# Decoder layer on eight cores: the first two blocks' codes as int32 over SyncE's queue, the other two pieces of group 0 centered on ScalarE

## The chip, the cores and the metric

One Trainium2 chip. The same program runs on all 8 cores, each on its own four of the 32 sequences, with no exchange between them. The time is the device time of the slowest core, in microseconds.

## What is computed

A decoder layer on x (32 sequences, 64 tokens, width 512): causal self-attention with 32 query and 8 key/value heads of 128, weights as int32 codes 0 to 15 with a scale per 128 rows; a channel attention against a context; a feed-forward part with ternary weights. A layer norm follows each. The change touches only the weights of the first projections:

```python
def _dequant(codes, scales):
    w = codes.astype(jnp.float32) - 8.0
    return w * jnp.repeat(scales, GS, axis=0)
q = hidden_states @ _dequant(q_codes, q_scales)
k = hidden_states @ _dequant(k_codes, k_scales)
v = hidden_states @ _dequant(v_codes, v_scales)
x = _layernorm(x + _L0_attn_ref(x, ...), axis=-1)
```

## The kernel before

The work goes by the eight key/value heads g, here called groups. A group's projection weights are six blocks of 4 x 128 columns (four query heads, K, V). The codes stand in HBM as int32. GpSimd's `load_qkv(g)` (L390 to L394) loads them with a DMA that casts to f16; groups 0 and 1 come in three pieces of two blocks each, the others whole. VectorE's `center` (L619 to L623) subtracts 8 from a piece in place and counts `centered`.

x is loaded transposed in two halves on SyncE's queue (L363, L364). ScalarE copies each half to f16 (`xh`, L488), VectorE makes the remainder (`xl`, L628). TensorE keeps busy on zeros for 11 matmuls (L845), then projects.

"project" (L861, L862) works in units of half a block: 2 chunks of 128 rows, each times xh and xl, four matmuls. Unit 2n is block n's first half and needs xl's first half; unit 2n + 1 needs the second. A unit writes one of three banks (`ring`), so unit n waits until VectorE has read unit n - 3 (`free_bank`). Chunks are scaled separately: ScalarE's "scale" (L505) multiplies chunk 0 by its scales ("scale n" below is that of block n), then VectorE adds chunks 1, 2 and 3 with three instructions (L661), called the first, second and third sum. The third ends the block (`block_sum`).

Then come the rotary products with `table` (on GpSimd "cross_q", on VectorE "cos_q" and others), half swaps on ScalarE (L533), scores, softmax, values, and the output product with weights scaled by `s_rows`. These are scales that the first steps split into two f16 parts (`s_top` L491, `s_unit` L492, `s16` L494, L412), send to HBM (L366) and load back spread over the partitions (L373).

Each engine's order comes from a table of numbers, `AT` and `ONCE` (L73 to L106): `order(...)` sorts the steps of an engine by `BEGIN[g]` plus the step's number. The numbers only set the order; an engine runs its steps in that order and waits on semaphores. Each DMA counts 16 on its semaphore when it has landed.

```python
steps = [(BEGIN[g] + at, name, g, i) for name in names if name in AT for g in range(NKV) for i, at in enumerate(AT[name])]
steps += [(ONCE[name], name, 0, 0) for name in names if name in ONCE]
return [step[1:] for step in sorted(steps)]
```

ScalarE begins with five loads on its own queue (L482 to L485): the output scales, the projection scales, `table`, `ident` and `mask32`. The step "mask" (L508 to L512) makes three constants of the last two.

Of the kernel before, what the change touches and what calls it, by code (L numbers as in the profile page):

```python
# [29 lines left out]
F32 = mybir.dt.float32  # L30
F16 = mybir.dt.float16
BF16 = mybir.dt.bfloat16
ALU = mybir.AluOpType
# [19 lines left out]
PIECE = 2  # L53
# [52 lines left out]
ONCE = {"residual_0": 90.00, "residual_1": 122.00, "mask": 1.56, "context": 793.36, "context_turned": 959.65, "context_low": 858.63, "context_turned_low": 902.04}  # L106
# [66 lines left out]
def decoder_layer(nc, w_qkv, w_out, s_qkv, s_out, s_parts, x_t, ctx_nat, ctx_tr, w_ffn, a_gate, a_up, a_down,  # L173
                  table_d, mask_d, ident_d, out_d):
    with ExitStack() as ctx:
        def sb(name, shape, dt):
            return ctx.enter_context(nc.sbuf_tensor(name, shape, dt))
# [4 lines left out]
        def sem(name):  # L182
            return ctx.enter_context(nc.semaphore(name))
# [66 lines left out]
        r2 = sb("r2", [P, TILES, HID], F32)  # L250
        x1h, x1l = (a[:].rearrange("p k c -> p (k c)").rearrange("p (t f) -> p t f", t=TILES) for a in (xh, xl))
# [26 lines left out]
        const_in, scale_in, s32_in = sem("const_in"), sem("scale_in"), sem("s32_in")  # L278
        ctx_in, ctx_turned_in, small_in = sem("ctx_in"), sem("ctx_turned_in"), sem("small_in")
# [78 lines left out]

        block = ctx.enter_context(nc.Block())

        @block.sync
        def _(sp):
            for arrived, ks in zip(x_in, X_HALVES):  # L363
                sp.dma_start(x32[:, ks, :], x_t[:, ks, :]).then_inc(arrived, 16)  # L364
# [24 lines left out]
        def _(pool):  # L389
            def load_qkv(g):  # L390
                width = QKV_W // len(w_in[g])
                for i, arrived in enumerate(w_in[g]):
                    cols = slice(i * width, (i + 1) * width)
                    pool.dma_start(w[:, g, cols], w_qkv[g, :, cols]).then_inc(arrived, 16)  # L394
# [18 lines left out]
            for what, g, i in order("load", "cross_q", "finish_q", "normalise", "context_low", "context_turned_low"):  # L413
# [6 lines left out]
                elif what == "cross_q":  # L420
                    pool.wait_ge(block_sum, BLOCKS * g + QUERY[2 * i + 1] + 1)
                    if g == 0:
                        pool.wait_ge(const_in, 48)
# [57 lines left out]
        def _(act):  # L481
            act.dma_start(s32[:], s_out).then_inc(s32_in, 16)  # L482
            act.dma_start(sc_qkv[:], s_qkv).then_inc(scale_in, 16)
            for dst, src in ((table, table_d), (ident, ident_d), (mask32, mask_d)):
                act.dma_start(dst[:], src).then_inc(const_in, 16)  # L485
            for arrived, ks in zip(x_in, X_HALVES):
                act.wait_ge(arrived, 16)
                nc.scalar.activation(xh[:, ks, :], x32[:, ks, :], ACT.Copy).then_inc(xh_ready, 1)  # L488

            act.wait_ge(s32_in, 16)  # L490
            nc.scalar.activation(s_top[:], s32[:], ACT.Copy, scale=S_UNIT).then_inc(s_top_ready, 1)  # L491
            nc.scalar.activation(s_unit[:], s32[:], ACT.Copy, scale=S_UNIT).then_inc(s_top_ready, 1)  # L492
# [3 lines left out]
            for what, g, i in order("scale", "center_out", "mask", "exp", "swap_q", "swap_k", "copy_v", "copy_p", "split_high", "context",  # L496
                                    "context_turned"):
                par = g % 2
                if what == "scale":

                    n = BLOCKS * g + i
                    if n >= 3:
# [3 lines left out]
                                         scale=sc_qkv[:, g, i, 0:1]).then_inc(act_scaled, 1)  # L506
                elif what == "mask":
                    act.wait_ge(const_in, 48)  # L508
# [109 lines left out]
        def _(dve):  # L618
# [7 lines left out]
            for n, ks in enumerate(X_HALVES):  # L626
                dve.wait_ge(xh_ready, n + 1)
                nc.vector.tensor_tensor(xl[:, ks, :], x32[:, ks, :], xh[:, ks, :], ALU.subtract).then_inc(xl_ready, 1)  # L628
            dve.wait_ge(scale_in, 16)
            for what, g, i in order("center", "sum", "scale_low", "scale_high", "cross_k", "cos_k", "cos_q",  # L630
                                    "finish_k", "top", "inverse", "split_low"):
                par = g % 2
                if what == "center":
                    center(g, i)
# [39 lines left out]
                elif what in ("cross_k", "cos_k"):  # L674
                    dve.wait_ge(block_sum, BLOCKS * g + K + 1)
                    if g == 0:
                        dve.wait_ge(const_in, 48)
# [8 lines left out]
                elif what == "cos_q":  # L686
                    dve.wait_ge(block_sum, BLOCKS * g + QUERY[2 * i + 1] + 1)
                    if g == 0:
                        dve.wait_ge(const_in, 48)
# [145 lines left out]
        def _(pe):  # L835
# [14 lines left out]
            for what, g, i in order("project", "scores", "turn_v", "turn_p", "values", "output", "residual_0", "residual_1"):  # L850
                par = g % 2
                if what == "project":
                    block_i, half = i // 2, i % 2
                    pe.wait_ge(centered, PIECES * g + block_i // PIECE + 1)
# [46 lines left out]
                elif what == "turn_v":  # L901
                    pe.wait_ge(block_sum, BLOCKS * g + V + 1)
                    pe.wait_ge(exp_ready, 2 * g + 2)
                    if g == 0:
                        pe.wait_ge(const_in, 48)
# [234 lines left out]
```

## Time and profile before

| | |
|---|---|
| median of 3 runs | 214.49 us (214.45 to 215.43) |
| the execution that was profiled | 215.74 us |
| its span on core 7, the slowest | 213.9 us |
| spans of the 8 cores | 209.1 to 213.9 us |
| TensorE busy in matmuls | 184.8 us, 86% of the span |
| VectorE busy | 167.8 us, 78% |
| ScalarE busy | 139.6 us, 65% |
| GpSimd busy | 87.2 us, 41% |

The span runs from the first to the last instruction of a core; the execution's time has some 2 us more around it. Times in the rows count from the span's start. PE is TensorE, DVE VectorE, ACT ScalarE, POOL GpSimd, SP SyncE; a q behind the name is the engine's sequencer, which issues DMAs. PEclk is the granted share of TensorE's clock of 2.4 GHz.

### The profile page before, as it was taken

Reading aid. Unit: us, or ns where it says so; the run is one execution under the profiler, and the core shown is the slowest. Engines: PE = TensorE matmul, PEld = TensorE weight load, DVE = VectorE, ACT = ScalarE, POOL = GpSimd, SP = SyncE. Lnnn points to the kernel's source line nnn. Section 1 sums busy time; section 2 is a strip of 40 time slices with the busy share of each in tenths; the row PEclk is TensorE's granted clock in tenths of the full one; section 3 lists DMA queues with packets and bytes.
Section 4 is the critical chain, followed back from the end, with each engine's and each line's share of the span. In section 5 each row is a group of like instructions: output and inputs, shape, how many; then the busy total and the mean of one; then the engine's idle time right before and its main releaser. Section 6 shows DMA issues by size and latency. Waiting matters only on the chain.

```text
span 213.9 us, 4581 instructions; the slowest of 8 cores (209.1 to 213.9 us)
## 1 busy us (share of the span) xinstructions
PE 184.8 (86%) x1544; PEld 126.2 (59%) x1544; DVE 167.8 (78%) x368; ACT 139.6 (65%) x369; POOL 87.2 (41%) x99
## 2 busy tenths in 40 slices
PE   7187776879999999999999979999699888999970
PEld 2055564656856766767667546444377776787840
DVE  0369989999999999999999985426898986443384
ACT  3426669789699598697795995741699974433420
POOL 8306264272473462552634543127478731000002
PEclk9979999999999999999999996799999999999997
DMA  5999999999799999999992710004999950000002
GB/s 121 164 176 165 170 162 234 151 233 184 137 136 179 182 183 159 190 253 170 209 171 61 139 62 0 0 3 64 148 152 152 193 111 0 3 0 3 0 3 98
DMA packets 7942, 26.32 MB, mean 123 GB/s; under 512 B 1168, under 2 KB 1616, under 8 KB 7920
## 3 DMA queue, kind: packets, MB, share of 16 engines
q0 software_dynamic: 3744, 14.81, 42.9%
q1 hardware_dynamic: 3552, 10.83, 23.1%
q10 hardware_dynamic: 624, 0.39, 0.9%
q8 instruction: 13, 0.21, 0.4%
q14 instruction: 9, 0.07, 0.1%
HBM read 40.25 MB, written 0.59 MB: 191 GB/s over the span
## 4 chain that ended last, share of the span: by engine, by line
PE 71%; DVE 9%; ACT 7%; issue 6%; DMA 4%; POOL 1%; POOLq 0%; DVEq 0%; ACTq 0%
PE ring L861 10%; PE ring L862 9%; PE ps_s L897 7%; PE acc L882 6%; PE acc L883 6%; PE acc L884 6%; DMA w<-in_w_qkv 4%; PE ps_o L926 3%; PE acc L1021 2%; PE acc L994 2%; ACT prob L524 2%; PE ring L972 2%; PE acc L1022 2%; PE ring L1013 2%; PE ring L1012 2%
## 5 line engine op out<-in xcount | busy, mean ns | idle before, releaser
L861 PE MATMUL ring<-xh,w 128*128 128x256 f16 x192 | 46.0, 277 | 13.8 <-issue 8.5
L661 DVE SCALAR_TENSOR_TENSOR part<-ring,sc_qkv,part 128x256 f32<-128x256 f32 x96 | 45.1, 476 | 3.1 <-ACT part L505 2.3
L862 PE MATMUL ring<-xl,w 128*128 128x256 f16 x192 | 46.0, 277 | 0.0
L505 ACT ACTIVATE part<-ring,sc_qkv 128x256 f32<-128x256 f32 x48 | 23.2, 484 | 25.8 <-PE ring L862 25.6
L430 POOL TENSOR_TENSOR q_rot<-q_rot,q_sw 128x512 f32<-128x512 f32 x16 | 20.9, 1306 | 39.2 <-ACT q_sw L533 29.8
L861 PEld LDWEIGHTS ring<-xh,w 128*128 128x128 f16 x192 | 19.4, 101 | 27.6 <-issue 18.8
L354 POOL TENSOR_TENSOR q_js<-q_all,table 128x512 f32<-128x512 f32 x16 | 20.3, 1270 | 24.2 <-DVE q_all L661 23.5
L882 PE MATMUL acc<-wo,oh 128*128 128x512 f16 x64 | 25.3, 395 | 0.1
L883 PE MATMUL acc<-wo_low,oh 128*128 128x512 f16 x64 | 25.3, 395 | 0.0
L884 PE MATMUL acc<-wo,ol 128*128 128x512 f16 x64 | 25.2, 394 | 0.0
L524 ACT ACTIVATE prob<-ps_s,top 128x64 f32<-128x64 f32 x64 | 19.4, 331 | 2.7 <-DVE top L701 2.6
L533 ACT ACTIVATE q_sw<-q_js 64x512 f32<-64x512 f32 x32 | 20.2, 630 | 0.9
L862 PEld LDWEIGHTS ring<-xl,w 128*128 128x128 f16 x192 | 19.0, 99 | 2.5
L452 POOL TENSOR_TENSOR rstd<-meanvar,minus_half 128x1 f32<-128x1 f32 x6 | 3.9, 644 | 38.0 <-DVE meanvar L723 38.0
L606 ACT ACTIVATE pn<-ring,ag 128x128 f32<-128x128 f32 (+1 forms) x20 | 7.6, 379 | 16.0 <-PE ring L1013 16.0
L897 PEld LDWEIGHTS ps_s<-k_rot,q_rot 128*128 128x128 f32 x128 | 16.4, 200 | 0.3
L897 PE MATMUL ps_s<-k_rot,q_rot 128*128 128x64 f32 x128 | 16.0, 281 | 0.0
L545 ACT ACTIVATE wo<-wo 128x2048 f16<-128x2048 f16 x8 | 15.6, 1952 | 0.0
L661 DVE SCALAR_TENSOR_TENSOR q_all<-ring,sc_qkv,part 128x256 f32<-128x256 f32 x32 | 15.2, 475 | 0.1
L524 ACT ACTIVATION_READ_ACCUMULATOR prob<-ps_s,top 128x1 f32 x64 | 14.3, 224 | 0.0
L1013 PE MATMUL ring<-xl,w 128*128 128x128 f16 (+1 forms) x80 | 11.8, 224 | 0.0
L1012 PE MATMUL ring<-xh,w 128*128 128x128 f16 (+1 forms) x80 | 11.8, 224 | 0.0
(143 smaller groups left out, 461.4 us busy)
## 6 DMA issues: line engine op xcount, KB each, us to landing
s_rows<-s_parts SPq DMA_DIRECT2D x8, 1024.0 KB, 18.6
w<-in_w_qkv POOLq DMA_DIRECT2D x6, 768.0 KB, 16.1
wo<-in_w_out POOLq DMA_DIRECT2D x8, 512.0 KB, 18.5
w<-in_w_ffn POOLq DMA_DIRECT2D x5, 768.0 KB, 18.3
w<-in_w_qkv POOLq DMA_DIRECT2D x6, 256.0 KB, 12.0
x<-in_x_t SPq DMA_DIRECT2D x2, 256.0 KB, 4.8
x<-in_ctx_nat SPq DMA_DIRECT2D x1, 512.0 KB, 19.5
ct<-in_ctx_tr SPq DMA_DIRECT2D x1, 512.0 KB, 23.3
```

What stands on the lines that cost most here:

```text
L354: return engine.tensor_tensor(out.rearrange("p s h q -> p h s q"), q_all[:, par, 2 * pair:2 * pair + 2, :].rearrange("p h (s q) -> p h s q ...
L430: nc.gpsimd.tensor_tensor(q_rot[:, par, i], q_rot[:, par, i], q_sw[:, i], ALU.add).then_inc(q_final, 1)
L505: nc.scalar.activation(part[:, n % 3, 0, :], ring[2 * n % RING][:, 0:TOK], ACT.Copy, scale=sc_qkv[:, g, i, 0:1]).then_inc(act_scaled, 1)
L524: ins = nc.scalar.activation(prob[:, par, n, :], ps_s[:, n * SEQ:(n + 1) * SEQ], ACT.Exp, bias=top[:, par, n:n + 1], accum_out=total[:, pa ...
L533: nc.scalar.activation(q_sw[upper:upper + HALF, i], q_js[lower:lower + HALF, i], ACT.Copy).then_inc(q_swapped[i], 1)
L661: nc.vector.scalar_tensor_tensor(out, ring[(2 * n + c // 2) % RING][:, c % 2 * TOK:(c % 2 + 1) * TOK], sc_qkv[:, g, block_i, c:c + 1], par ...
L861: nc.tensor.matmul(out, lhs, by_sequence(xh[:, c, :]), start=True, stop=False)
L862: m = nc.tensor.matmul(out, lhs, by_sequence(xl[:, c, :]), start=False, stop=True)
L882: nc.tensor.matmul(acc[j][:], oh[:, par, j, h, :], high, start=False, stop=False)
L883: nc.tensor.matmul(acc[j][:], oh[:, par, j, h, :], low, start=False, stop=False)
L884: ins = nc.tensor.matmul(acc[j][:], ol[:, par, j, h, :], high, start=False, stop=end)
L897: ins = nc.tensor.matmul(ps_s[:, n * SEQ:(n + 1) * SEQ], q_rot[:, par, pair, s].rearrange("p h q -> p (h q)"), k_rot[:, par, s * SEQ:(s + ...
```

## The change

The first piece of group 0, blocks 0 and 1, is no longer loaded by GpSimd. SyncE loads each of the two blocks as plain int32 (128 x 512, 256 KB) into a buffer that stands idle at that time (`codes`, a view of `r2`), one behind each half of x. VectorE centers a block out of `codes` into `w` right behind the remainder of that half of x, and waits for the codes there, ahead of every sum. Pieces 1 and 2 of group 0 are still loaded by GpSimd, now as its first two, and ScalarE centers them: "center_1" and "center_2", whose numbers stand between the scales. VectorE's own centers begin with group 1. `ident` and `mask32` are loaded on SyncE's queue behind the codes; `table` stays on ScalarE's, with a semaphore of its own. "mask" moves behind scale 3. ScalarE converts `s_top` between the two halves of x. The waits of TensorE on centered weights follow.

```diff
-ONCE = {"residual_0": 90.00, "residual_1": 122.00, "mask": 1.56, ...
+ONCE = {"center_1": -30.00, "center_2": -5.00, "residual_0": 90.00, "residual_1": 122.00, "mask": 10.5, ...
...
+        codes = r2[:].rearrange("p t f -> p (t f)").bitcast(I32)
...
+        def block_cols(i):
+            return slice(i * BLOCK_W, (i + 1) * BLOCK_W)
...
-            for arrived, ks in zip(x_in, X_HALVES):
-                sp.dma_start(x32[:, ks, :], x_t[:, ks, :]).then_inc(arrived, 16)
+            for i, ks in enumerate(X_HALVES):
+                sp.dma_start(x32[:, ks, :], x_t[:, ks, :]).then_inc(x_in[i], 16)
+                sp.dma_start(codes[:, block_cols(i)], w_qkv[0, :, block_cols(i)]).then_inc(codes_in[i], 16)
+            for dst, src in ((ident, ident_d), (mask32, mask_d)):
+                sp.dma_start(dst[:], src).then_inc(const_in, 16)
...
                 for i, arrived in enumerate(w_in[g]):
+                    if g == 0 and i == 0:
+                        continue
...
-            for dst, src in ((table, table_d), (ident, ident_d), (mask32, mask_d)):
-                act.dma_start(dst[:], src).then_inc(const_in, 16)
-            for arrived, ks in zip(x_in, X_HALVES):
-                act.wait_ge(arrived, 16)
+            act.dma_start(table[:], table_d).then_inc(table_in, 16)
+
+            def x_high(i):
+                ks = X_HALVES[i]
+                act.wait_ge(x_in[i], 16)
                 nc.scalar.activation(xh[:, ks, :], x32[:, ks, :], ACT.Copy).then_inc(xh_ready, 1)
 
+            x_high(0)
             act.wait_ge(s32_in, 16)
             nc.scalar.activation(s_top[:], s32[:], ACT.Copy, scale=S_UNIT).then_inc(s_top_ready, 1)
+            x_high(1)
             nc.scalar.activation(s_unit[:], s32[:], ACT.Copy, scale=S_UNIT).then_inc(s_top_ready, 1)
...
+                elif what in ("center_1", "center_2"):
+                    piece = 1 + int(what == "center_2")
+                    act.wait_ge(w_in[0][piece], 16)
+                    cols = slice(piece * PIECE * BLOCK_W, (piece + 1) * PIECE * BLOCK_W)
+                    nc.scalar.activation(w[:, 0, cols], w[:, 0, cols], ACT.Copy, bias=-8.0).then_inc(centered_by_act, 1)
...
                 nc.vector.tensor_tensor(xl[:, ks, :], x32[:, ks, :], xh[:, ks, :], ALU.subtract).then_inc(xl_ready, 1)
+                dve.wait_ge(codes_in[n], 16)
+                nc.vector.tensor_scalar(w[:, 0, block_cols(n)], codes[:, block_cols(n)], -8.0, None,
+                                        ALU.add).then_inc(first_centered, 1)
...
-                    center(g, i)
+                    if g >= 1:
+                        center(g, i)
...
-                    pe.wait_ge(centered, PIECES * g + block_i // PIECE + 1)
+                    if g >= 1:
+                        pe.wait_ge(centered, PIECES * (g - 1) + block_i // PIECE + 1)
+                    elif block_i < PIECE:
+                        pe.wait_ge(first_centered, block_i + 1)
+                    else:
+                        pe.wait_ge(centered_by_act, block_i // PIECE)
```

ScalarE from the last step of the scale split to scales 4 and 5, before (L505 is a scale, L533 a swap):

```order
L494 ACTIVATE s<-s_top 32x512
L505 ACTIVATE part<-ring,sc_qkv 128x256 x3
L509 ACTIVATE identb<-ident 128x128
L510 ACTIVATE ident_unit<-ident 128x128
L511 ACTIVATE mask<-mask 128x512
L505 ACTIVATE part<-ring,sc_qkv 128x256
L533 ACTIVATE q_sw<-q_js 64x512 x2
L505 ACTIVATE part<-ring,sc_qkv 128x256 x3
```

And with the change (L520 is a scale, L526 a center, L553 a swap):

```order
L509 ACTIVATE s<-s_top 32x512
L520 ACTIVATE part<-ring,sc_qkv 128x256
L526 ACTIVATE w<-w 128x1024
L520 ACTIVATE part<-ring,sc_qkv 128x256 x2
L526 ACTIVATE w<-w 128x1024
L520 ACTIVATE part<-ring,sc_qkv 128x256
L529 ACTIVATE identb<-ident 128x128
L530 ACTIVATE ident_unit<-ident 128x128
L531 ACTIVATE mask<-mask 128x512
L553 ACTIVATE q_sw<-q_js 64x512 x2
L520 ACTIVATE part<-ring,sc_qkv 128x256 x3
```

A center has come in behind scale 0 and another behind scale 2, and the mask's three steps have gone behind scale 3.

VectorE from its first instruction to block 0's end, before (L622 is a center, L661 a sum):

```order
L625 MEMSET idle 128x256
L628 TENSOR_TENSOR xl<-x,xh 128x512 x2
L622 TENSOR_SCALAR w<-w 128x1024
L661 SCALAR_TENSOR_TENSOR part<-ring,sc_qkv,part 128x256
L622 TENSOR_SCALAR w<-w 128x1024
L661 SCALAR_TENSOR_TENSOR part<-ring,sc_qkv,part 128x256 x2
L661 SCALAR_TENSOR_TENSOR q_all<-ring,sc_qkv,part 128x256
L661 SCALAR_TENSOR_TENSOR part<-ring,sc_qkv,part 128x256
L622 TENSOR_SCALAR w<-w 128x1024
```

And with the change (L650 is the center out of the int32 codes, whose buffer r2 reads as r, L685 a sum):

```order
L645 MEMSET idle 128x256
L648 TENSOR_TENSOR xl<-x,xh 128x512
L650 TENSOR_SCALAR w<-r 128x512
L648 TENSOR_TENSOR xl<-x,xh 128x512
L650 TENSOR_SCALAR w<-r 128x512
L685 SCALAR_TENSOR_TENSOR part<-ring,sc_qkv,part 128x256 x3
L685 SCALAR_TENSOR_TENSOR q_all<-ring,sc_qkv,part 128x256
L685 SCALAR_TENSOR_TENSOR part<-ring,sc_qkv,part 128x256
```

Both int32 centers stand ahead of the first sum; the f16 centers among the sums of group 0 are gone.

## Rows read from the trace of the kernel before

**Rows 1.** The cores: span and mean granted clock

```profile
core 7: 213.9 us, clock 0.971
```

**Rows 2.** Timeline of the start: start us, us, engine line op, idle before

```profile
0.74 0.85 SPq L364 DMA_DIRECT2D x<-in_x_t  x2
1.25 3.37 POOL L394 DMA_DIRECT2D w<-in_w_qkv  x6 [0.80 <-POOLq L1123]
1.65 0.45 ACTq L485 DMA_DIRECT2D table<-in_table_d  x1
```

**Rows 3.** The DMA view's issues: count, KB each, us to landing

```profile
table<-in_table_d ACTq DMA_DIRECT2D x1, 128.0 KB, 8.2
mask<-in_mask_d ACTq DMA_DIRECT2D x1, 32.0 KB, 11.7
```

**Rows 4.** Tile w, landings, windows 1.6:2.0 (pieces 0, 1) and 2.3:2.6 (1, 2)

```profile
DMA to landing us min/median/max: 8.6/9.3/10.1
...
DMA to landing us min/median/max: 10.1/10.8/11.5
```

**Rows 5.** Tile x, landings, window 1.1:1.4, both halves

```profile
DMA to landing us min/median/max: 3.3/4.8/6.2
```

**Rows 6.** Stretches: each engine's busy us, PEclk, DMA share, GB/s

```profile
2.00:4.00 2.00, 2.00 (x6) 0.76 (x5) 0.00 (x0) 0.82 (x1) 2.00 (x4) 1.00 0.91 250
10.00:13.00 3.00, 2.38 (x12) 1.70 (x13) 1.29 (x4) 0.48 (x1) 0.27 (x1) 0.53 1.04 155
```

**Rows 7.** Timeline, first center, first matmul, first matmul of unit 2

```profile
9.95 0.61 DVE L622 TENSOR_SCALAR w<-w 128x1024 f16<-128x1024 f16 x1 [1.22 <-DMA w<-in_w_qkv]
10.62 0.40 PE L861 MATMUL ring<-xh,w 128*128 128x256 f16 x1 [4.55 <-DVE w L622]
12.30 0.42 PE L861 MATMUL ring<-xh,w 128*128 128x256 f16 x1
```

**Rows 8.** Line L622, all centers on VectorE: ns min/median/max

```profile
L622 DVE TENSOR_SCALAR w<-w x24: 414/417/611, 9.9 to 114.7; 128x1024 f16<-128x1024 f16 x24
```

**Rows 9.** Timeline, scale 1, block 1's first sum, unit 4, scale 2

```profile
13.40 0.48 ACT L505 ACTIVATE part<-ring,sc_qkv 128x256 f32<-128x256 f32 x1 [1.17 <-PE ring L862]
13.91 0.48 DVE L661 SCALAR_TENSOR_TENSOR part<-ring,sc_qkv,part 128x256 f32<-128x256 f32 x1 [0.43 <-ACT part L505]
14.88 0.27 PE L861 MATMUL ring<-xh,w 128*128 128x256 f16 x1 [0.93 <-issue]
15.52 0.48 ACT L505 ACTIVATE part<-ring,sc_qkv 128x256 f32<-128x256 f32 x1 [1.65 <-PE ring L862]
```

**Rows 10.** Timeline, scale 4 and the sum on it

```profile
18.61 0.48 ACT L505 ACTIVATE part<-ring,sc_qkv 128x256 f32<-128x256 f32 x1
19.38 0.99 DVE L661 SCALAR_TENSOR_TENSOR part<-ring,sc_qkv,part 128x256 f32<-128x256 f32 x2
```

**Rows 11.** Line L515, a Copy over 128 x 1024 on ScalarE

```profile
L515 ACT ACTIVATE ch<-x x1: 1062/1062/1062, 128.7 to 128.7; 128x1024 f16<-128x1024 f32 x1
```

**Rows 12.** Stretches, VectorE in group 0 and 1

```profile
16.00:28.80 12.80, 9.99 (x79) 7.61 (x80) 12.52 (x30) 7.88 (x17) 6.72 (x6) 1.00 1.00 166
```

**Rows 13.** Timelines of core 0, then core 1: first cosine, a row maximum

```profile
15.91 0.68 DVE L354 TENSOR_TENSOR q_rot<-q_all,table 128x512 f32<-128x512 f32 x1
101.01 0.68 DVE L701 TENSOR_REDUCE top<-ps_s 128x8 f32<-128x512 f32 x1
18.60 0.68 DVE L354 TENSOR_TENSOR q_rot<-q_all,table 128x512 f32<-128x512 f32 x1
103.70 0.68 DVE L701 TENSOR_REDUCE top<-ps_s 128x8 f32<-128x512 f32 x1
```

**Rows 14.** The scales s_rows for g = 0: issue, landing, first reader

```profile
17.00 1.16 SPq L373 DMA_DIRECT2D s_rows<-s_parts  x2
DMA to landing us min/median/max: 19.0/19.0/19.0
37.55 1.22 DVE L669 TENSOR_TENSOR wo_low<-wo,s_rows 128x2048 f16<-128x2048 f16 x1
```

More of the change, by code:

```diff
@@ L30 @@
 F32 = mybir.dt.float32
+I32 = mybir.dt.int32
 F16 = mybir.dt.float16
@@ L105 @@
 BEGIN = (0.00, 96.30, 195.20, 293.42, 391.70, 489.90, 588.23, 686.58)
-ONCE = {"residual_0": 90.00, "residual_1": 122.00, "mask": 1.56, "context": 793.36, "context_turned": 959.65, "context_low": 858.63, "context_turned_low": 902.04}
+ONCE = {"center_1": -30.00, "center_2": -5.00, "residual_0": 90.00, "residual_1": 122.00, "mask": 10.5, "context": 793.36, "context_turned": 959.65, "context_low": 858.63, "context_turned_low": 902.04}
 def order(*names):
@@ L278, in decoder_layer @@
         const_in, scale_in, s32_in = sem("const_in"), sem("scale_in"), sem("s32_in")
+        table_in, codes_in, first_centered = sem("table_in"), [sem("codes_in0"), sem("codes_in1")], sem("first_centered")
+        centered_by_act = sem("centered_by_act")
         ctx_in, ctx_turned_in, small_in = sem("ctx_in"), sem("ctx_turned_in"), sem("small_in")
@@ L422, in _ @@
                     if g == 0:
-                        pool.wait_ge(const_in, 48)
+                        pool.wait_ge(table_in, 16)
                     if g >= 1:
@@ L495, in _ @@
             act.wait_ge(scale_in, 16)
-            for what, g, i in order("scale", "center_out", "mask", "exp", "swap_q", "swap_k", "copy_v", "copy_p", "split_high", "context",
+            for what, g, i in order("scale", "center_1", "center_2", "center_out", "mask", "exp", "swap_q", "swap_k", "copy_v", "copy_p", "split_high", "context",
                                     "context_turned"):
@@ L506, in _ @@
                                          scale=sc_qkv[:, g, i, 0:1]).then_inc(act_scaled, 1)
+                elif what in ("center_1", "center_2"):
[3 more added lines that the diff above has]
+                    nc.scalar.activation(w[:, 0, cols], w[:, 0, cols], ACT.Copy, bias=-8.0).then_inc(centered_by_act, 1)
                 elif what == "mask":
-                    act.wait_ge(const_in, 48)
+                    act.wait_ge(const_in, 32)
                     nc.scalar.activation(identb[:], ident[:], ACT.Copy)
@@ L676, in _ @@
                     if g == 0:
-                        dve.wait_ge(const_in, 48)
+                        dve.wait_ge(table_in, 16)
                     m, out, done = (1, k_js[:], k_crossed) if what == "cross_k" else (0, k_rot[:, par], k_rotated)
@@ L688, in _ @@
                     if g == 0:
-                        dve.wait_ge(const_in, 48)
+                        dve.wait_ge(table_in, 16)
                     if g >= 2:
@@ L904, in _ @@
                     if g == 0:
-                        pe.wait_ge(const_in, 48)
+                        pe.wait_ge(const_in, 32)
                     for t in range(TILES):
```

## The prediction

> **What bounds the kernel now.** I read the span first, then the waits and the chain that ended last at the start of the program, then the DMA landings there. The slowest core spans 213.9 us [rows 1]; the execution that was profiled took 215.74 us, 1.25 above the median of 214.49, so I work with differences and add them to the median. TensorE cannot project before the first two blocks' codes are there. SyncE's two x halves are issued from 0.74 us and GpSimd's six pieces of codes from 1.25 to 4.6 [rows 2], but the first piece, blocks 0 and 1, lands at 1.25 + 8.6 = 9.85 us [rows 4], VectorE centers it at 9.95 and the first matmul starts at 10.62 [rows 7]. From 10 to 13 us TensorE is granted 0.53 of its clock, mostly its lower level [rows 6], after having stood idle. Then VectorE's sums lead: block 1's first sum starts at 13.91, block 0's third follows it and frees the bank for block 2, whose first unit starts at 14.88 and is scaled by ScalarE at 15.52 [rows 9]. From 16 to 28.8 us VectorE is busy for 12.52 of 12.80 us [rows 12]: whatever delays it there delays all that follows. That a shift of the start is carried on shows between two cores: the first cosine product starts at 15.91 on core 0 and 18.60 on core 1, and the row maximum of g = 5 at 101.01 and 103.70, both times 2.69 apart [rows 13].
>
> **The landing of block 1's codes** is the term everything hangs on. Block 0's codes now come second in SyncE's queue and block 1's fourth, behind both halves of x. What is saved: GpSimd's queue has one piece less. Nothing less is read: two int32 loads of 256 KB read what the casting piece read (512 KB, written as 256). SyncE's first two transfers landed at 0.74 + 3.3 = 4.0 and 1.2 + 6.2 = 7.4 us [rows 2, 5]. How the queues share: ScalarE's table, ident and mask are small (128, 64 and 32 KB), yet the table, issued at 1.65, took 8.2 us and landed at 9.85, with piece 0; the mask, issued two places later, took 11.7 us and so landed after 13.35, beside piece 2 (issued at 2.4, two steps of 0.56 after 1.25, plus 11.5 = 13.9) [rows 2 to 4]. Small transfers in another queue thus advanced step for step with GpSimd's pieces, not ahead. If SyncE's do so too, block 1's codes complete when all that was moved by piece 2's landing has been moved again, less ident and mask (96 KB), which now stand behind them, 0.4 us at one piece's 512 KB read per 2 us (piece 1 landed at 1.8 + 10.1 = 11.9, piece 2 at 13.9) [rows 4]: 13.5 us. The other end: SyncE's queue goes wholly ahead, and 512 KB follow the 7.4 us at the 250 GB/s of 2 to 4 us [rows 6], 9.4 us. The middle is 11.5. I take **12.4**, nearer the step-for-step end, since table and mask show that twice, and short of it, since SyncE's queue is already moving when GpSimd's first piece starts.
>
> "Each SDMA engine round-robins between the queue rows it has work for, at *packet* granularity", says the Trainium skill (DMA: Bandwidth & Descriptors, section on queues, rings and completion order); its rules for kernel authors add that spreading transfers over issuing engines brings no bandwidth. The landings of table and mask agree with it, and by the rule alone the change would cost what the 13.5 us give, 1.1 us more than I forecast.
>
> **The path from there, by core 7's steps.** Landing to VectorE 0.10 (9.85 to 9.95), 12.5. The int32 center over 128 x 512 is nowhere in the trace: between 0.42 (the median of the f16 centers of 128 x 1024 [rows 8]) and the 0.61 that the first of them took [rows 7]; I take 0.55, and 0.06 to TensorE, 13.1. Unit 2 at the lower clock to ScalarE 1.10 (12.30 to 13.40), 14.2. Scale to block 1's first sum 0.51 (13.40 to 13.91), 14.7; over block 0's third sum and the freed bank to unit 4 0.97 (13.91 to 14.88), 15.7; unit to ScalarE at the higher clock 0.64, 16.35 [rows 7, 9]. Before this was 15.52: **+0.8 us**. If the clock is still low for unit 4, add 0.46 (1.10 less 0.64). TensorE has now run two units in scraps at about 8 and 11 us with idle time between, so a later rise is possible.
>
> **Centering on ScalarE.** Center 1 stands between scale 0 and scale 1. Its piece is GpSimd's first and lands near 10 us, and scale 1 has to wait for block 1's codes longer, so center 1 is covered by that wait; without cover it would cost its own length. Center 2 stands between scales 2 and 3, where ScalarE had no gap: from scale 2 at 15.52 to scale 4 at 18.61 it is full with scale, three mask preparations and two swaps [rows 9, 10]. A 128 x 1024 Copy takes 1.06 us [rows 11], some 0.97 from start to start. Scale 4 then starts at 16.35 + 3.09 + 0.97 = 20.4, and the sum on it at 20.4 + 0.51 = 20.9; before, 19.38, of which 0.26 was slack (18.61 + 0.51 = 19.12). So the center adds 0.97 - 0.26 = **+0.7 us**. Its bounds: 0, should VectorE be late by itself, and 1.06.
>
> **What VectorE is rid of** brings nothing: center 1 stood in the wait for scale 1, and center 2 in the wait for scale 2, which ends at 15.52 + 0.51 = 16.03 [rows 9]. If that cover were gone, they would give back 0.42 us each [rows 8]. Two issues fewer on ScalarE bring its table load forward by about 0.9 us (0.45 each, as the table's [rows 2]), on no path, as x's second half and the codes end later. **The scales of the output weights**: the split now has its second conversion behind x's second half, so s_parts and s_rows leave perhaps 2.5 us later; s_rows lands at 17.00 + 19.0 = 36.0 and is read at 37.55 [rows 14]. With the reader 1.5 us later, 0.5 us of slack is left. The added waits on table_in and const_in are for transfers that land before 14 us and are read after 17.
>
> **Sum:** 0.8 + 0.7 = +1.5 us on the slowest core, all of it before the full stretch of VectorE, so carried to the end: 214.49 + 1.5 = **216.0 us**, against the profiled execution 215.74 + 1.5 = 217.2.
>
> **Rivals.** (a) *Partial precedence.* SyncE's descriptors are queued before GpSimd's first packets move, and block 1's codes land between 9.8 and 11.9. Break-even is 12.4 - 1.5 = 10.9 us. For it: x's first half and most of block 0's codes go before GpSimd's queue moves. Against: SyncE's second transfer had 6.2 us to landing already when only two were queued. Time 213.4 to 215.6, middle 214.5. (b) *The other side:* SyncE's queue is served first and block 1's codes land at 9.4. Then ScalarE's center 1 leads: its piece lands near 9.9, center 1 ends by 11.0, block 1's first sum starts at 11.5, scale 2 at 11.5 + 0.97 + 0.64 = 13.1, 2.4 us earlier than now; less the 0.7 of center 2, -1.7 us: 212.8. It decides from a landing below 9.8 us. Against it stand table and mask. (c) *Both worse:* a landing at 13.5 us and the low clock for unit 4, 1.1 + 0.46 more: 217.6; part of the forecast's own range. (d) *The scales' loads become a wait* of VectorE at 39 us; a fraction of a microsecond, within the range.
>
> **Chances.** A difference of 0.5%, 1.07 us, is what a measurement can tell from none. The forecast with (c) and (d), above +1.07, 0.52; (a), 0.28; (b) with landings below 9.8, 0.20. The range reaches from (b)'s 212.8 to (c)'s 217.6. The likeliest case by itself is 215.6 to 217.6.
>
> **What would show it.** In the changed profile: block 1's codes landing near 12.4 us, its center on VectorE after 12; scale 2 at about 16.3; ScalarE without a gap from scale 2 to scale 4, scale 4 near 20.4, and the sum on it waiting for ScalarE; VectorE's full stretch begun 1.5 us later and all later steps as before. Wrong if block 1's center starts before 10.9, or if the first cosine product is earlier than 17.9 on core 7, or if scale 4's sum does not wait.

## The result: 218.25 us, slower by 1.5%

The changed kernel takes 218.25 us at the median of four executions, against 214.75 us before on the same chip; 217.6 was the upper end of the forecast's range. The profiled execution, at 221.02 us, was in the slow state that some executions of any kernel fall into (so was e4's profiled one), and such executions are left out of all ratios and mean spans. The other three (217.56 to 218.81) give a ratio of 1.0148 with an interval of 1.0096 to 1.0200, +3.2 us where +1.5 was forecast. Where single cores of the profiled execution are read, they are cores 5 and 7, not core 1, its slowest.

The time is set by the slowest core; what the change does to a core shows in the mean of all eight spans. That mean goes from 211.2 us (56 executions before, on three chips) to 215.1 (three of the change), +3.9. The slowest core stood 1.6 us above the mean before and 1.0 in those three.

### The profile after

The cores, span and mean granted clock (before: core 7, 213.9 us [rows 1]):

```profile
core 5: 216.1 us, clock 0.960
core 7: 215.3 us, clock 0.950
```

Block 1's codes, which read as r, from issue to landing, first on core 7, then on core 5 (before, the first piece [rows 4]):

```profile
core 7 of [0, 1, 2, 3, 4, 5, 6, 7], span 215.3 us
...
L372 SPq DMA_DIRECT2D r<-in_w_qkv x1: 429/429/429, 2.1 to 2.1; - x1
...
DMA to landing us min/median/max: 10.6/10.6/10.6
...
core 5 of [0, 1, 2, 3, 4, 5, 6, 7], span 216.1 us
...
DMA to landing us min/median/max: 12.6/12.6/12.6
```

Issued at 2.11 us, they land at 12.7 us on core 7 and 14.7 on core 5. Over the eight cores it is 12.7 to 14.7, mean 13.7; the first piece before landed at 7.8 to 9.85, mean 8.8. Core 7, the latest before, is the earliest here. That is a matter of the execution: in e2 below, whose first loads are those of before, core 7's piece lands at 8.45 us. The second half of x waits in the same queue: on core 7 it lands at 10.7 us instead of 7.4.

VectorE on core 7, timeline: the second int32 center, block 1's first sum, the first cosine product, the sum on scale 4 (before [rows 7, 9, 10]; cosine 17.86):

```profile
12.75 0.63 DVE L650 TENSOR_SCALAR w<-r 128x512 f16<-128x512 int32 x1 [0.68 <-DMA r<-in_w_qkv]
...
15.02 0.48 DVE L685 SCALAR_TENSOR_TENSOR part<-ring,sc_qkv,part 128x256 f32<-128x256 f32 x1 [0.73 <-ACT part L520]
...
19.73 0.68 DVE L358 TENSOR_TENSOR q_rot<-q_all,table 128x512 f32<-128x512 f32 x1
...
22.05 1.00 DVE L685 SCALAR_TENSOR_TENSOR part<-ring,sc_qkv,part 128x256 f32<-128x256 f32 x2 [0.73 <-ACT part L520]
```

ScalarE on core 7, timeline: center 1, scales 1 and 2, center 2, scale 3, and scale 4 behind mask and swaps (before [rows 9, 10]):

```profile
12.65 1.04 ACT L526 ACTIVATE w<-w 128x1024 f16<-128x1024 f16 x1
14.51 0.47 ACT L520 ACTIVATE part<-ring,sc_qkv 128x256 f32<-128x256 f32 x1 [0.82 <-PE ring L891]
17.05 0.48 ACT L520 ACTIVATE part<-ring,sc_qkv 128x256 f32<-128x256 f32 x1 [2.06 <-PE ring L891]
17.42 1.05 ACT L526 ACTIVATE w<-w 128x1024 f16<-128x1024 f16 x1
18.81 0.48 ACT L520 ACTIVATE part<-ring,sc_qkv 128x256 f32<-128x256 f32 x1 [0.34 <-PE ring L891]
...
21.54 1.06 ACT L520 ACTIVATE part<-ring,sc_qkv 128x256 f32<-128x256 f32 x2
```

Stretches of core 7: busy us of PE, PEld, DVE, ACT, POOL, then PEclk, DMA share, GB/s (before [rows 6]):

```profile
10.00:13.00 3.00, 0.78 (x4) 0.43 (x4) 0.94 (x2) 2.28 (x5) 1.05 (x1) 0.50 1.02 194
13.00:17.00 4.00, 3.12 (x15) 1.76 (x14) 3.01 (x7) 1.17 (x2) 0.21 (x2) 0.50 1.09 176
17.00:20.00 3.00, 3.00 (x17) 2.09 (x15) 2.13 (x5) 2.61 (x6) 1.15 (x1) 0.51 1.11 196
20.00:24.00 4.00, 2.64 (x22) 1.97 (x20) 3.17 (x8) 2.42 (x5) 2.35 (x2) 1.00 1.01 154
```

The reader is to see two things. TensorE holds its lower level of 1.2 GHz until 20 us, through all of the first four blocks; before, core 7 was granted 0.93 of 2.4 GHz between 13 and 17. And TensorE had little to do before it: 0.78 of 3 us. The lower clock lengthens scale 1 to scale 2 from 2.12 to 2.54 us (13.40 to 15.52; 14.51 to 17.05), and makes scale 3 wait 0.34 us for TensorE, a gap in ScalarE's full stretch.

The same path on core 5, VectorE: before, the first center, the first sum of block 0, the sum on scale 4, row maxima of g = 0 and g = 5; then the same points after, from the second int32 center.

```profile
9.35 1.20 DVE L622 TENSOR_SCALAR w<-w 128x1024 f16<-128x1024 f16 x1 [0.63 <-DMA w<-in_w_qkv]
...
19.36 1.00 DVE L661 SCALAR_TENSOR_TENSOR part<-ring,sc_qkv,part 128x256 f32<-128x256 f32 x2
...
29.70 0.69 DVE L701 TENSOR_REDUCE top<-ps_s 128x8 f32<-128x512 f32 x1 [0.86 <-PE ps_s L897]
...
103.79 0.68 DVE L701 TENSOR_REDUCE top<-ps_s 128x8 f32<-128x512 f32 x1
```

```profile
14.69 0.63 DVE L650 TENSOR_SCALAR w<-r 128x512 f16<-128x512 int32 x1 [0.68 <-DMA r<-in_w_qkv]
...
23.99 1.00 DVE L685 SCALAR_TENSOR_TENSOR part<-ring,sc_qkv,part 128x256 f32<-128x256 f32 x2 [0.73 <-ACT part L520]
...
34.47 0.69 DVE L725 TENSOR_REDUCE top<-ps_s 128x8 f32<-128x512 f32 x1 [0.86 <-PE ps_s L926]
...
107.83 0.69 DVE L725 TENSOR_REDUCE top<-ps_s 128x8 f32<-128x512 f32 x1
```

Core 5 is later by 4.63 us at the sum on scale 4, by 4.77 at the first row maximum and by 4.04 at that of g = 5. Core 7 is later by 2.67, 2.82 (29.71 to 32.53) and 4.00 (103.09 to 107.09). So the two cores differ twice: up to the first row maximum, and again behind it. The second difference is another stretch at the lower clock, in group 1. Core 7, the same two microseconds before and after, and VectorE's wait that follows:

```profile
38.00:40.00 2.00, 1.06 (x8) 0.61 (x8) 2.00 (x5) 1.90 (x5) 1.37 (x1) 1.00 0.98 151
...
38.00:40.00 2.00, 2.00 (x11) 1.56 (x11) 1.72 (x5) 0.96 (x3) 0.00 (x0) 0.50 0.99 145
...
40.31 0.48 DVE L685 SCALAR_TENSOR_TENSOR part<-ring,sc_qkv,part 128x256 f32<-128x256 f32 x1 [0.59 <-ACT part L520]
```

Core 5 is the reverse: it had such a stretch before (0.69 granted from 33 to 37 us, the same wait of 0.59 at 37.48) and has none after. Before, cores 4, 5 and 6 show it; after, all but cores 5 and 6. In the mean over the cores it adds only some 0.3 us: +4.3 at the first row maximum, +4.6 at that of g = 5.

Why core 7, the slowest before, did not show the cost to come is in a stretch far behind, on core 7 before:

```profile
129.00:137.00 8.00, 8.00 (x31) 4.48 (x31) 3.05 (x6) 5.04 (x18) 3.16 (x2) 0.57 0.00 0
```

From g = 5's row maximum to its end, core 7 took 213.9 - 103.1 = 110.8 us before, and core 5 212.3 - 103.8 = 108.5, with a clock of 1.00 in that stretch; the eight cores' mean is 108.8. After, core 7 takes 215.3 - 107.1 = 108.2. So some 2.3 us of the slowest core's time before came from behind the groups, which is why core 7's span grew by 1.5 us only although its g = 5 came 4.0 later.

### The profile page after: what moved, and what is told of

Same layout as the page of the kernel before. It is cut to its first block, busy times and chain, and to the rows that moved or that the text cites. A ratio compares the mean times of both kernels' runs of the same rounds, so it can differ in the third digit from the quotient of the medians.

```text
span 219.1 us, 4583 instructions; the slowest of 8 cores (214.7 to 219.1 us)
## 1 busy us (share of the span) xinstructions
PE 187.2 (85%) x1544; PEld 128.1 (58%) x1544; DVE 167.9 (77%) x367; ACT 141.4 (65%) x371; POOL 86.5 (39%) x98
## 4 chain that ended last, share of the span: by engine, by line
PE 70%; ACT 8%; DVE 7%; issue 6%; DMA 6%; POOL 1%; SPq 1%; POOLq 0%; ACTq 0%; DVEq 0%
PE ring L890 10%; PE ring L891 9%; PE ps_s L926 7%; DMA r<-in_w_qkv 6%; PE acc L911 6%; PE acc L913 5%; PE acc L912 5%; PE ps_o L955 3%; PE acc L1050 2%; PE acc L1023 2%; PE ring L1001 2%; ACT prob L544 2%; PE acc L1051 2%; PE ring L1042 2%; PE ring L1041 2%
## 5 line engine op out<-in xcount | busy, mean ns | idle before, releaser
L890 PE MATMUL ring<-xh,w 128*128 128x256 f16 x192 | 48.4, 287 | 16.6 <-issue 8.0
L891 PE MATMUL ring<-xl,w 128*128 128x256 f16 x192 | 48.4, 287 | 0.0
L685 DVE SCALAR_TENSOR_TENSOR part<-ring,sc_qkv,part 128x256 f32<-128x256 f32 x96 | 45.1, 476 | 3.9 <-ACT part L520 3.2
L520 ACT ACTIVATE part<-ring,sc_qkv 128x256 f32<-128x256 f32 x48 | 23.1, 482 | 25.6 <-PE ring L891 25.3
L890 PEld LDWEIGHTS ring<-xh,w 128*128 128x128 f16 x192 | 20.0, 104 | 30.7 <-issue 22.2
L358 POOL TENSOR_TENSOR q_js<-q_all,table 128x512 f32<-128x512 f32 x16 | 20.3, 1269 | 23.1 <-DVE q_all L685 22.4
L891 PEld LDWEIGHTS ring<-xl,w 128*128 128x128 f16 x192 | 19.6, 102 | 3.1
L553 ACT ACTIVATE q_sw<-q_js 64x512 f32<-64x512 f32 x32 | 20.2, 630 | 0.9
L685 DVE SCALAR_TENSOR_TENSOR q_all<-ring,sc_qkv,part 128x256 f32<-128x256 f32 x32 | 15.1, 473 | 0.2
L544 ACT ACTIVATION_READ_ACCUMULATOR prob<-ps_s,top 128x1 f32 x64 | 14.4, 225 | 0.0
```

What stands on the lines that cost most here:

```text
L358: return engine.tensor_tensor(out.rearrange("p s h q -> p h s q"), q_all[:, par, 2 * pair:2 * pair + 2, :].rearrange("p h (s q) -> p h s q ...
L520: nc.scalar.activation(part[:, n % 3, 0, :], ring[2 * n % RING][:, 0:TOK], ACT.Copy, scale=sc_qkv[:, g, i, 0:1]).then_inc(act_scaled, 1)
L544: ins = nc.scalar.activation(prob[:, par, n, :], ps_s[:, n * SEQ:(n + 1) * SEQ], ACT.Exp, bias=top[:, par, n:n + 1], accum_out=total[:, pa ...
L553: nc.scalar.activation(q_sw[upper:upper + HALF, i], q_js[lower:lower + HALF, i], ACT.Copy).then_inc(q_swapped[i], 1)
L685: nc.vector.scalar_tensor_tensor(out, ring[(2 * n + c // 2) % RING][:, c % 2 * TOK:(c % 2 + 1) * TOK], sc_qkv[:, g, block_i, c:c + 1], par ...
L890: nc.tensor.matmul(out, lhs, by_sequence(xh[:, c, :]), start=True, stop=False)
```

## The experiments

The first column of numbers is the median time, then the ratio to the kernel before with its 95% interval, then the mean span of the eight cores. The last two are worked out from one trace of each kernel, all eight cores: where the codes of block 1 land, and the mean start of the first row maximum, where VectorE first reads the scores of g = 0. The experiments ran on three chips, each beside the kernel before, so two kernels are compared by their ratios, not their medians; the mean span before is 211.2 us on each of the three.

| kernel | us | ratio | mean span | codes of block 1 | first row maximum |
|---|---|---|---|---|---|
| before | 214.6 | | 211.2 | 7.8 to 9.85 | 28.96 |
| the change | 218.25 | 1.0148 (1.0096 to 1.0200) | 215.1 | 12.7 to 14.7 | 33.30 |
| e1, loads alone | 217.62 | 1.0136 (1.0103 to 1.0170) | 214.1 | 12.4 to 14.4 | 32.03 |
| e2, ScalarE's centers alone | 215.45 | 1.0046 (1.0020 to 1.0071) | 212.0 | as before | 30.04 |
| e3, GpSimd held | 220.03 | 1.0268 (1.0221 to 1.0314) | 215.9 | 7.0 to 9.8 | 32.85 |
| e4, x before codes | 219.41 | 1.0179 (1.0126 to 1.0233) | 215.2 | 12.7 to 14.3 | 32.49 |
| e5, clock held in the change | 220.82 | 1.0270 (1.0232 to 1.0308) | 216.5 | as the change | 33.99 |
| e6, clock held before | 214.09 | 0.9967 (0.9942 to 0.9992) | 210.6 | as before | 28.26 |
| e7, first piece by block | 214.46 | 0.9974 (0.9951 to 0.9996) | 211.2 | 8.9 to 10.8 | 28.73 |
| e8, constants later | 224.76 | 1.0457 (1.0428 to 1.0485) | 220.4 | 7.6 to 9.5 | 38.90 |
| e9, first piece third | 220.03 | 1.0255 (1.0200 to 1.0309) | 215.8 | 12.3 to 15.0 | 33.29 |
| e10, e7 and held clock | 214.78 | 1.0019 (0.9988 to 1.0050) | 211.0 | 8.5 to 10.7 | 28.58 |
| e11, e1 and a wait | 219.98 | 1.0261 (1.0200 to 1.0322) | 215.5 | 7.6 to 9.8 | 29.60 |
| e12, short hold | 219.33 | 1.0211 (1.0149 to 1.0273) | 215.0 | as the change | 32.83 |

**e1** is the change with VectorE's centers and the mask where they were:

```diff
-ONCE = {"center_1": -30.00, "center_2": -5.00, ... "mask": 10.5, ...
+ONCE = {... "mask": 1.56, ...
-                    if g >= 1:
+                    if g >= 1 or i >= 1:
                         center(g, i)
```

> The changed kernel with its loads and int32 centers, but pieces 1 and 2 of group 0 centered on VectorE again, at their old places, and the mask step at its old place. Theory A (the late landing of block 1's codes costs most, ScalarE's centers 0.7 to 1 us): 2.2 to 2.7 us above before; block 1's codes land at 12.5 to 15 us as with the change; ScalarE's gap between scale 2 and scale 4 is 1 us shorter than with the change. Rival B (ScalarE's centers cost most): within 0.7 us of before.

Measured +1.36%, 2.9 us, and +2.9 in the mean span: the loads alone carry three quarters of the change's 3.9. The lower clock comes with them. ScalarE on core 1, scales 1, 2 and 4:

```profile
15.68 0.47 ACT L520 ACTIVATE part<-ring,sc_qkv 128x256 f32<-128x256 f32 x1 [1.77 <-PE ring L891]
18.21 0.47 ACT L520 ACTIVATE part<-ring,sc_qkv 128x256 f32<-128x256 f32 x1 [2.06 <-PE ring L891]
...
21.79 0.47 ACT L520 ACTIVATE part<-ring,sc_qkv 128x256 f32<-128x256 f32 x1
```

The step from scale 1 to 2 is 2.53 as in the change, from 2 to 4 it is 3.58 where the change has 4.49: the 0.9 between them are ScalarE's center. The mean span is 1.0 us below the change's (214.1, 215.1); the two ratios cannot be told apart.

**e2** is the reverse, before with ScalarE's two centers and its late mask (TensorE's waits follow):

```diff
+ONCE = {"center_1": -30.00, "center_2": -5.00, ... "mask": 10.5, ...
+                elif what in ("center_1", "center_2"):
+                    ...
+                    nc.scalar.activation(w[:, 0, cols], w[:, 0, cols], ACT.Copy, bias=-8.0).then_inc(centered_by_act, 1)
...
-                    center(g, i)
+                    if g >= 1 or i == 0:
+                        center(g, i)
```

> The kernel before with its loads, and pieces 1 and 2 of group 0 centered on ScalarE and the mask step behind scale 3, as in the change. Theory A: 0.7 to 1.0 us above before; scale 2 starts where it did, scale 4 about 1.0 us later, the sum on it waits for it. Rival B (ScalarE's centers cost most of the 3 us): 2 to 3 us above before. Rival C (VectorE's relief pays for them): no difference.

Measured +0.46%, 1.0 us, and +0.8 in the mean span. ScalarE on core 7, scale 2, the center, scale 4; and VectorE's sum on it:

```profile
14.26 0.47 ACT L506 ACTIVATE part<-ring,sc_qkv 128x256 f32<-128x256 f32 x1 [2.00 <-PE ring L874]
14.63 1.05 ACT L512 ACTIVATE w<-w 128x1024 f16<-128x1024 f16 x1
...
18.29 0.48 ACT L506 ACTIVATE part<-ring,sc_qkv 128x256 f32<-128x256 f32 x1
...
18.80 1.00 DVE L668 SCALAR_TENSOR_TENSOR part<-ring,sc_qkv,part 128x256 f32<-128x256 f32 x2 [0.60 <-ACT part L506]
```

Scale 2 to scale 4 takes 4.03 instead of 3.09 us, and VectorE, which came without a wait before, waits 0.60. The step 3.09 + 0.97 of the prediction is there to 0.03.

**e3** keeps GpSimd's loads back until block 1's codes are there:

```diff
+            pool.wait_ge(codes_in[1], 16)
             load_qkv(0)
```

> The changed kernel, but GpSimd issues none of its loads before block 1's codes have landed. Theory A (the queues share the DMA engines step for step): block 1's codes land at 9 to 10 us instead of 12.5 to 14.7, their center follows within 0.2 us. Rival D (SyncE's queue is slow by itself, four transfers of 256 KB and their issue): they land after 12 us here too. The time says little, since pieces 1 and 2 come at 14 to 16 us then; I expect it within 1.5 us of the change.

Core 7, us from the issue of block 1's codes at 2.1 to their landing, and the center out of them:

```profile
DMA to landing us min/median/max: 7.1/7.1/7.1
...
9.53 0.42 DVE L651 TENSOR_SCALAR w<-r 128x512 f16<-128x512 int32 x1
```

Alone, SyncE's queue of four lands block 1's codes at 9.2 us on core 7, not 12.7, so GpSimd's traffic is what delays it: the queues share. Pieces 1 and 2 now land at 11.6 to 15.5 and 12.8 to 18.2 us, and ScalarE's center 1, which stands ahead of scale 1, waits for its piece: scale 1 starts at 14.88 in the mean with all its own data there. Most of the early landing is spent there, and the first row maximum is 0.45 us ahead of the change's. The ratio is 0.012 above the change's all the same, 2.6 us, so these come from elsewhere. The mean span is 0.8 us above the change's, and the slowest core stands 2.6 us above the mean instead of 1.0; on four cores VectorE waits 0.2 to 1.1 us for s_rows, which it does not in the change. The rest is open.

**e4** sends both halves of x ahead of both codes:

```diff
                 sp.dma_start(x32[:, ks, :], x_t[:, ks, :]).then_inc(x_in[i], 16)
+            for i in range(2):
                 sp.dma_start(codes[:, block_cols(i)], w_qkv[0, :, block_cols(i)]).then_inc(codes_in[i], 16)
```

> The changed kernel with SyncE's order x, x, codes, codes. Theory A (block 1's codes set the start of the sums, x's second half does not): x's second half lands near 7 us instead of 10.7 to 12.6, block 1's codes as with the change, 12.5 to 14.7; the time within 0.6 us of the change. Rival E (x's second half, through its two conversions and the ScalarE work queued behind it, is what holds the sums): 1.5 us or more faster than the change.

The second half of x lands at 5.0 to 7.6 us again; block 1's codes stay at 12.7 to 14.3, and neither the ratio nor the mean span (215.2 against 215.1) comes down. x's later half is not what holds: the fourth transfer is.

**e5** and **e12** hold TensorE's clock in the change by matmuls on zeros behind units 0 and 1, 16 and 8 of them, or 6 and 4:

```diff
                     m.then_inc(sums, 1)
+                    if g == 0 and i < 2:
+                        hold_clock(idle, ps_o, (16, 8)[i])
```

> The changed kernel with 16 more matmuls on zeros behind unit 0 and 8 more behind unit 1, so that TensorE is not idle between the scraps of work. Theory F (about 1 us of the change's loss is TensorE's lower clock through group 0): 0.5 to 1.2 us faster than the change; scale 1 to scale 2 takes 1.6 to 2.1 us instead of 2.5, and scale 2 to scale 4 4.0 instead of 4.5. Rival G (the clock there is hidden behind VectorE and ScalarE): the same as the change within 0.3 us; or slower, should the matmuls on zeros run at the lower clock and stand in front of units 1 and 2.

> The changed kernel with 6 matmuls on zeros behind unit 0 and 4 behind unit 1, 2 to 4 us that end ahead of x's second remainder and of block 1's center. Theory F (the lower clock costs the change about 0.9 us): where the clock is held, scale 1 to scale 2 in 2.1 us instead of 2.5 and scale 2 to scale 4 in 4.0 instead of 4.5, and the time up to 0.9 us shorter than with the change; where it is not held, the change's time. Rival M: more matmuls in front of units 1 and 2 only delay them, and the time is above the change's.

In e5 on core 6, TensorE's zeros behind unit 0, and ScalarE's scales 1, 2 and 4; below, two stretches of the same core:

```profile
8.47 4.67 PE L869 MATMUL ps_o<-idle 128*128 128x512 f16 x16
...
15.78 0.47 ACT L520 ACTIVATE part<-ring,sc_qkv 128x256 f32<-128x256 f32 x1 [2.22 <-PE ring L891]
17.90 0.47 ACT L520 ACTIVATE part<-ring,sc_qkv 128x256 f32<-128x256 f32 x1 [1.64 <-PE ring L891]
...
21.93 0.47 ACT L520 ACTIVATE part<-ring,sc_qkv 128x256 f32<-128x256 f32 x1
```

```profile
13.00:17.00 4.00, 3.18 (x21) 1.83 (x19) 1.85 (x5) 1.04 (x2) 0.00 (x0) 1.00 1.09 173
17.00:20.00 3.00, 2.11 (x16) 1.35 (x16) 2.56 (x7) 2.10 (x6) 1.27 (x1) 1.00 1.14 193
```

With 1.00 granted, scale 1 to 2 is 2.12 (not 2.54) and 2 to 4 is 4.03 (not 4.49): the lower clock costs the change 0.9 us there on core 7, and 0.42 and 0.32 in the mean over the cores, as some are granted the higher level again from scale 2 on. But the time does not come down. In e5, which is slower than the change, the zeros stand in TensorE's order ahead of units 1 and 2 and put off scale 1, from a mean start of 15.42 to 16.85. In e12 scale 1 is at 15.66 and the first row maximum 0.5 us earlier than the change's; its interval overlaps the change's and its mean span is the same (215.0, 215.1), with the slowest core 2.4 us above the mean instead of 1.0. A way to cash the clock was not found.

**e6** makes the zeros before the first unit 23 instead of 11 in the kernel before.

> The kernel before with 23 instead of 11 matmuls on zeros ahead of the first projection, which reach to 8.6 us at the higher and to 11 us at the lower clock. Theory F: 0.5 to 1.2 us faster than before, units 0 to 2 at the higher clock. Rival G: no difference.

Measured 0.9967 (0.9942 to 0.9992), about -0.7 us, and -0.6 in the mean span, the fastest. Core 1, two stretches:

```profile
7.00:10.00 3.00, 2.88 (x19) 1.53 (x17) 0.65 (x2) 1.24 (x3) 1.14 (x1) 1.00 1.03 165
10.00:13.00 3.00, 1.77 (x16) 1.16 (x14) 2.71 (x8) 0.73 (x2) 0.00 (x0) 1.00 1.03 166
```

The granted clock stays 1.00 where it was 0.53 on core 7 [rows 6]; scale 0 to scale 1 falls from 1.58 to 0.81 us in the mean over the cores, and 0.7 of it reaches the first row maximum (28.96 to 28.26).

**e7** splits before's first piece in two DMAs and centers of one block, both still GpSimd's and in its order, with TensorE's waits to match; **e10** is e7 with 20 zeros.

```diff
+                if g == 0:
+                    for b, arrived in enumerate(block_in):
+                        cols = slice(b * BLOCK_W, (b + 1) * BLOCK_W)
+                        pool.dma_start(w[:, g, cols], w_qkv[g, :, cols]).then_inc(arrived, 16)
```

> The kernel before with its first piece loaded by GpSimd's queue as two DMAs of one block each and centered block by block; GpSimd's queue, the cast and the amounts stay. Theory A: block 0 lands about 1 us ahead of block 1, and block 1 where the piece landed, so the first sum is no earlier than before; within 0.5 us of before. Rival H (an early block 0 is worth its lead): 0.8 us or more faster.

> The kernel before with its first piece loaded by GpSimd as two DMAs of one block (as in e7) and 20 matmuls on zeros instead of 11 (as in e6, 3 fewer). Theory K (the earlier block and the held clock act at different places and add up): 1.0 to 1.5 us faster than before. Rival L (both shorten the same stretch ahead of block 1's first sum): 0.5 to 0.8 us faster, as each alone.

e7: 0.9974, -0.6 us, with the mean span of before (211.2), so a core gains nothing in the mean. It is the finer grain of the change without SyncE, and it loses nothing: what makes the change slower is where the codes come from, not their split. e10 at 1.0019 cannot be told from before; its mean span is 0.2 us below before's and its slowest core 2.2 us above the mean (1.6 before). The two small gains do not add up; why e6's is not in it is open.

**e8** takes table, ident and mask out of the traffic ahead of the first piece:

```diff
+            sp.wait_ge(w_in[0][0], 16)
+            for dst, src in ((table, table_d), (ident, ident_d), (mask32, mask_d)):
+                sp.dma_start(dst[:], src).then_inc(const_in, 16)
```

> The kernel before with table, ident and mask loaded by SyncE only once the first piece has landed, so that less competes with it. Theory A (step for step sharing): piece 0 lands 0.4 to 0.9 us earlier and the time is 0.3 to 0.9 us shorter. Rival I (small transfers do not hold up the large ones): no difference.

The expectation, 0.3 to 0.9 us shorter, was missed by 10 us. Core 5: KB each and us to landing, and ScalarE's first use:

```profile
table<-in_table_d SPq DMA_DIRECT2D x1, 128.0 KB, 7.5
ident<-in_ident_d SPq DMA_DIRECT2D x1, 64.0 KB, 10.8
mask<-in_mask_d SPq DMA_DIRECT2D x1, 32.0 KB, 14.8
...
24.69 0.31 ACT L510 ACTIVATE identb<-ident 128x128 bf16<-128x128 f32 x1 [9.68 <-DMA mask<-in_mask_d]
```

32 KB issued at 9.88 land at 24.7, beside GpSimd's pieces. The pieces gain little: the first lands at 7.6 to 9.5 (before 7.8 to 9.85), the second 0.8 us earlier in the mean. The first row maximum moves by 9.9 us and the time by 4.57%, 9.8 us: a delay before VectorE's full stretch is carried on in full.

**e9** gives the kernel before the change's landing by another way. GpSimd issues the first piece behind pieces 1 and 2:

```diff
-                for i, arrived in enumerate(w_in[g]):
+                for i, arrived in sorted(enumerate(w_in[g]), key=lambda step: g == 0 and step[0] == 0):
```

> The kernel before, with GpSimd's queue issuing piece 0 (blocks 0 and 1) behind pieces 1 and 2, and nothing else. Theory A (the time follows the landing of blocks 0 and 1 one for one): the piece lands where piece 2 did, 13.1 to 14.1 us instead of 7.8 to 9.9, and the time is 3.5 to 4.8 us above before. Rival J (the start is hidden: later stages make up for it): less than 2 us above before, and the distance from the first cosine product to the row maximum of g = 5 shorter than 85.1 us.

Core 5, VectorE's first center and block 1's first sum:

```profile
15.14 0.43 DVE L622 TENSOR_SCALAR w<-w 128x1024 f16<-128x1024 f16 x1 [6.39 <-DMA w<-in_w_qkv]
...
18.91 0.48 DVE L661 SCALAR_TENSOR_TENSOR part<-ring,sc_qkv,part 128x256 f32<-128x256 f32 x1 [0.43 <-ACT part L505]
```

It lands at 12.3 to 15.0, mean 13.5, and the first row maximum is at 33.29. So a landing 4.7 us later in the mean costs 4.3 us in group 0 by itself, with no int32 and no SyncE in it. That this is also the change's 33.30 is a coincidence of two terms. Landing to scale 1 is 3.4 us in the mean here and 1.7 in the change, where block 0's units are already done; the change spends that again on the lower clock and center 2. The time is +2.55%, 5.5 us, above the 3.5 to 4.8 expected. The mean span is 4.6 us above before's, within it; the slowest core stands 2.6 us above the mean, where it was 1.6 before and 1.0 in the change, and why the cores stand apart more here stays open.

**e11** is e1 with GpSimd held only until block 0's codes are there, as a middle between e1 and e3.

```diff
+            pool.wait_ge(codes_in[0], 16)
             load_qkv(0)
```

> The changed loads with VectorE's centers (e1), and GpSimd issues its pieces only when block 0's codes have landed. Theory A: block 1's codes land at 7.5 to 10 us, pieces 1 and 2 at 10.5 to 14; the sums then wait for piece 1, whose center stands among them; the time is 0 to 2 us above before, well under e1. Rival D (SyncE's loads are late by themselves): block 1's codes at 12 us or later and the time of e1 or more.

The time, +2.6% or 5.6 us, is far above the 0 to 2 us expected. Block 1's codes do land at 7.6 to 9.8 and the first row maximum is at 29.60, 2.4 us ahead of e1's. But everything behind is late: at the next group's row maximum the mean lead over e1 is gone (47.11 against 46.47). VectorE on core 7:

```profile
41.46 1.23 DVE L694 TENSOR_TENSOR wo_low<-wo,s_rows 128x2048 f16<-128x2048 f16 x1 [5.39 <-DMA s_rows<-s_parts]
```

The first of the scales' loads is issued at 20.9 and takes 20.5 us, where the change's, issued at 20.3, takes 14.2; its reader, free 5 us earlier than in the change, waits 5.39 us. Six cores wait there, 2.1 us in the mean of eight. The traffic that was held back at the start meets loads that have little slack.

## Why the prediction was wrong

The direction, to which the prediction gave little more than an even chance (0.52), the place and the mechanism held; the size did not, by more than a factor of two, and three terms share it. None of its three signs of being wrong came: two stood for an earlier start and one for a center without cost, none for a landing that is later still.

In the mean over the cores scale 4 starts 4.4 us later (17.87 to 22.31), where the forecast had 1.8. Of the 2.6 between, 1.3 is the landing, 1.0 the core that the sum started from and some 0.4 the clock.

- **The landing of block 1's codes, taken at 12.4 us.** This is the step that failed. The prediction had the right value among its ends, 13.5 us for queues that advance step for step, and went 1.1 us short of it by granting SyncE a head start. (It put the issue of pieces 1 and 2 at 1.8 and 2.4 us; they were issued at 2.0 and 2.5, which moves that end to 13.6 at most.) Measured: 13.7 in the mean, 12.7 to 14.7. e3 shows the sharing (9.2 without GpSimd's traffic on core 7), e9 what a late landing alone costs. The rule quoted from the Trainium skill (DMA: Bandwidth & Descriptors, queues, rings and completion order) agrees with that landing.
- **One core for all.** The sum went by core 7, the slowest in the profile before, whose first piece landed at 9.85 us where the mean is 8.8. Its landing moved by 2.9 us, the others' by 4.6 to 5.6. Core 5's sum is 5.45 for the landing, 2.39 less from landing to scale 1, 0.42 to scale 2, 1.40 to scale 4, 0.25 less for VectorE's own slack: 4.63. Core 7's is 2.85 - 1.74 + 0.42 + 1.40 - 0.26 = 2.67. Which core is slowest changes from one execution to the next: in the 56 of the kernel before, each core is the slowest between three and twelve times, core 7 four times.
- **The lower clock.** It was an option of 0.46 in rival (c). On core 7 it is 0.42 for unit 4 plus 0.46 in scale 2 to scale 4 (4.49 against e5's 4.03), which the prediction had not priced. "A later rise is possible" understated it: PEclk is 0.50 until 20 us. e5 shows both sizes. In the mean the change loses less by it against before, some 0.2 in each step, as some cores had the lower level before too and some regain the higher one earlier.
- **Centering on ScalarE, +0.7.** Right in size: +0.94 and a wait of 0.60 in e2, 0.8 us in its mean span, and 1.0 between e1's and the change's. Center 1 was covered, as forecast (12.65 to 13.69, scale 1 at 14.51).
- **The steps between.** Center at 12.75 (12.5), scale 1 at 14.51 (14.2), first sum 15.02 (14.7), so landing to sum was right within 0.1. Scale 2 at 17.05 (16.35) and scale 4 at 21.54 (20.4) are off by the landing and the clock alone. The sum on scale 4 waits, as forecast; ScalarE is not without a gap up to it.
- **The int32 center, 0.55.** 0.42 or 0.43 alone (e3, core 1 of the change) and 0.63 where GpSimd's subtraction of the scales runs beside it, as on cores 5 and 7.
- **VectorE's relief** brought nothing, as e2 shows. **s_rows** was late but no wait: issued at 20.3 instead of 17.0, with its reader 3.5 us later at 41.04.
- **The rivals.** (a) and (b) needed SyncE ahead of GpSimd; no core shows it, and the earliest landing is at 12.7. (c) was the direction, still too small. e11 made (d) true in another kernel, where VectorE waited 5.4 us on core 7 and 2.1 in the mean, not a fraction of one.

That +4.3 us at the first row maximum became +3.2 in the time has two parts. The profiled execution of the change is 1.0 us longer in the mean span than the other three (216.05, 215.1), half of it by core 1, so its late points may stand somewhat high. And the mean span grew by 3.9, but the slowest core stands 0.5 us less above it. Whether that is the change's doing or chance cannot be told from three executions.

## What to carry to other kernels

Here a second queue moved nothing past the first: the fourth transfer of SyncE's queue landed at 9.2 us by itself and at 12.7 beside GpSimd's. So cost the last transfer that a path needs as if all queues advanced step for step, and if the rows show that twice, do not shade it. Where the slowest of eight cores sets the time, take the terms of a difference from the mean of all cores, not from the one that happens to be slowest in the profile. Work in scraps ahead of a late transfer went with a low clock behind it (0.78 us busy of 3, then 0.50 granted until 20 us), so price that with the wait.

## What was not expected of the hardware

- A small transfer that stands third in its queue, beside a full one, takes as long as large ones: 32 KB took 14.8 us (e8), and 11.7 before when issued at the start [rows 3]; 256 KB in fourth place took 10.6 to 12.6.
- The same transfer lands 2 us apart on cores of one program: 12.7 and 14.7 us.
- A tensor_scalar from int32 to f16 over 128 x 512 takes 0.42 us (e3), as much as f16 to f16 over twice as many columns [rows 8]; f16 to f16 over the same 128 x 512 took 0.29 in e7.
- With GpSimd's loads held until the first codes are there, a load of scales issued at 20.9 us took 20.5 us (e11); in the change, issued at 20.3, it took 14.2.
